# Sharing the rank comparisons of a bucket sort between VectorE and ScalarE, with one PSUM bank for the ranks

## What was changed

Of the four tiles of a step, VectorE compares the first two only. ScalarE compares the other two, tile by tile, with the function Sign: the key minus the slot's own key, whose negative is a new tile `minus` made on VectorE. A sign is -1, 0 or 1 where the comparison gave 0 or 1, so ScalarE turns the sums of those two columns into ranks when it copies them (scale 0.5, bias 63.5), and the copy is now two instructions. The spread keys lie in two PSUM tiles for each buffer (`dps` for VectorE, `aps` for ScalarE, 256 columns each). To make room, the ranks have one PSUM tile instead of two, so the rank matmuls of a step wait for the copy of the step before; and `nps`, which the end of a window uses, shares a tile with `stp`, which the beginning uses, so the first matmul of a window waits for `mask_set` of the window before.

```diff
@@ -1437,23 +1437,23 @@
         sb, ps, sem = scope(nc, ctx, k)
         lin = sb("bs_lin", 2 * B.cols, BF16)
         srow, sel = sb("bs_srow", P, BF16, NT + 1), sb("bs_sel", NT * P, BF16, NT + 1)
-        shift, one, slot, key = sb("bs_shift", P, BF16), sb("bs_one", 1, BF16), sb("bs_slot", 1), sb("bs_key", NT)
+        shift, one, slot, key, minus = sb("bs_shift", P, BF16), sb("bs_one", 1, BF16), sb("bs_slot", 1), sb("bs_key", NT), sb("bs_minus", NT)
         lt = [sb(f"bs_lt{r}", GE, BF16) for r in range(R.size)]
         rk = [sb(f"bs_rk{r}", G, BF16) for r in range(R.size)]
         oh = [sb(f"bs_oh{r}", GE, BF16) for r in range(R.size)]
         sd, lst, ends = sb("bs_sd", 2 * NT, BF16), sb("bs_lst", B.cols, BF16), sb("bs_ends", NT, BF16)
         differs = sb("bs_differs", NT, BF16)
         rows, mask = sb("bs_rows", P, BF16, 2 * NT), sb("bs_mask", P, F32, NT)
-        stp, rtp, nps = ps("bs_stp", P), ps("bs_rtp", P, BF16), ps("bs_nps", NT)
-        rps = [ps(f"bs_rps{r}", G) for r in range(R.size)]
-        dps = [ps(f"bs_dps{r}", GE) for r in range(R.size)]
+        stp, rtp, rps = ps("bs_stp", P + NT), ps("bs_rtp", P, BF16), ps("bs_rps", G)
+        nps = stp[:, P:]
+        dps, aps = ([ps(f"bs_{x}{r}", GE // 2) for r in range(R.size)] for x in ("dps", "aps"))
         sps = ps("bs_sps", B.cols)
         raw_in, stored = sem("bs_raw_in", own=True), sem("bs_stored", own=True)
         step, ready, raw_free, raw_go, turned, srow_set, window_done, sd_set, rows_turned, rows_set, ends_set, mask_set, lst_set, out_go, kept, keyed = (
             sem("bs_" + x) for x in ("step", "ready", "raw_free", "raw_go", "turned", "srow_set", "window_done", "sd_set", "rows_turned",
                                      "rows_set", "ends_set", "mask_set", "lst_set", "out_go", "kept", "keyed"))
-        d_made, l_made, ranked, rk_set, oh_made, placed = ([sem(f"bs_{x}{r}") for r in range(R.size)] for x in
-                                                           ("d_made", "l_made", "ranked", "rk_set", "oh_made", "placed"))
+        d_made, l_made, a_made, ranked, rk_set, oh_made, placed = ([sem(f"bs_{x}{r}") for r in range(R.size)] for x in
+                                                           ("d_made", "l_made", "a_made", "ranked", "rk_set", "oh_made", "placed"))
         last_q = NQ - 1
         fields = sps[:, :].rearrange("p (q j f) -> p f q j", j=G, f=FQ)
 
@@ -1489,6 +1489,7 @@
                 nw = B.windows(pe, s)
                 for r in range(R.size):
                     pe.sem_inc(l_made[r], 1)
+                    pe.sem_inc(a_made[r], 1)
                     pe.sem_inc(rk_set[r], 1)
                     pe.sem_inc(placed[r], 1)
                 pe.sem_inc(srow_set, 1)
@@ -1497,25 +1498,30 @@
                     half = (w & 1) * B.cols
                     pe.wait_ge(raw_in, w * 16 + 16)
                     pe.wait_ge(srow_set, w + 1)
-                    nc.tensor.matmul(stp[0:NT, :], lin[:, bass.ds(half, NT)], k["ident_b"][:, :], start=True, stop=True).then_inc(turned, 1)
+                    pe.wait_ge(mask_set, w + 1)
+                    nc.tensor.matmul(stp[0:NT, 0:P], lin[:, bass.ds(half, NT)], k["ident_b"][:, :], start=True, stop=True).then_inc(turned, 1)
                     for q in range(NQ + 2):
                         if q < NQ:
                             r = R.slot(q)
                             pe.wait_ge(l_made[r], R.before(w, q) + 1)
+                            pe.wait_ge(a_made[r], R.before(w, q) + 1)
                             if q == 0:
                                 pe.wait_ge(srow_set, w + 2)
                             for j in range(G):
                                 t = q * G + j
-                                last = nc.tensor.matmul(dps[r][:, j * P:(j + 1) * P], sel[:, t * P:(t + 1) * P], srow[:, :],
+                                into = (dps if j < 2 else aps)[r]
+                                last = nc.tensor.matmul(into[:, j % 2 * P:(j % 2 + 1) * P], sel[:, t * P:(t + 1) * P], srow[:, :],
                                                         start=True, stop=True)
                             last.then_inc(d_made[r], 1)
                         if 1 <= q <= NQ:
                             p = q - 1
                             r = R.slot(p)
                             pe.wait_ge(l_made[r], R.before(w, p) + 2)
-                            pe.wait_ge(rk_set[r], R.before(w, p) + 1)
+                            pe.wait_ge(a_made[r], R.before(w, p) + 2)
+                            before = R.slot(p - 1 if p else last_q)
+                            pe.wait_ge(rk_set[before], R.before(w, p - 1) + 2 if p else R.done(w, before) + 1)
                             for j in range(G):
-                                last = nc.tensor.matmul(rps[r][:, j:j + 1], lt[r][:, j * P:(j + 1) * P], one[:, :], start=True, stop=True)
+                                last = nc.tensor.matmul(rps[:, j:j + 1], lt[r][:, j * P:(j + 1) * P], one[:, :], start=True, stop=True)
                             last.then_inc(ranked[r], 1)
                         if q >= 2:
                             p = q - 2
@@ -1531,7 +1537,7 @@
                     pe.wait_ge(sd_set, w + 1)
                     pe.wait_ge(mask_set, w + 1)
                     nc.tensor.transpose(rtp[0:2 * NT, :], sd[:, :], k["ident_b"][:, :]).then_inc(rows_turned, 1)
-                    nc.tensor.matmul(nps[:, :], shift[:, :], sd[:, 0:NT], start=True, stop=True).then_inc(rows_turned, 1)
+                    nc.tensor.matmul(nps, shift[:, :], sd[:, 0:NT], start=True, stop=True).then_inc(rows_turned, 1)
 
             @block.scalar
             def _(act):
@@ -1540,12 +1546,23 @@
                 act.wait_ge(ready, 1)
                 with act.Fori(0, nw) as w:
                     act.wait_ge(turned, w + 1)
-                    nc.scalar.copy(srow[0:NT, :], stp[0:NT, :]).then_inc(srow_set, 1)
-                    for q in range(NQ):
-                        r = R.slot(q)
-                        act.wait_ge(ranked[r], R.before(w, q) + 1)
-                        act.wait_ge(oh_made[r], R.before(w, q) + 1)
-                        nc.scalar.copy(rk[r][:, :], rps[r][:, :]).then_inc(rk_set[r], 1)
+                    nc.scalar.copy(srow[0:NT, :], stp[0:NT, 0:P]).then_inc(srow_set, 1)
+                    act.wait_ge(keyed, w + 1)
+                    for q in range(NQ + 1):
+                        if q < NQ:
+                            r = R.slot(q)
+                            act.wait_ge(d_made[r], R.before(w, q) + 1)
+                            act.wait_ge(rk_set[r], R.before(w, q) + 1)
+                            for j in range(2, G):
+                                last = nc.scalar.activation(lt[r][:, j * P:(j + 1) * P], aps[r][:, (j - 2) * P:(j - 1) * P], ACT.Sign,
+                                                            bias=minus[:, q * G + j:q * G + j + 1])
+                            last.then_inc(a_made[r], 1)
+                        if q >= 1:
+                            r = R.slot(q - 1)
+                            act.wait_ge(ranked[r], R.before(w, q - 1) + 1)
+                            act.wait_ge(oh_made[r], R.before(w, q - 1) + 1)
+                            nc.scalar.activation(rk[r][:, 2:], rps[:, 2:], ACT.Copy, bias=(P - 1) / 2.0, scale=0.5)
+                            nc.scalar.copy(rk[r][:, 0:2], rps[:, 0:2]).then_inc(rk_set[r], 1)
                     act.wait_ge(placed[R.slot(last_q)], R.before(w, last_q) + 2)
                     act.wait_ge(kept, w + 1)
                     act.wait_ge(rows_turned, w * 2 + 2)
@@ -1584,15 +1601,16 @@
                 with dve.Fori(0, nw) as w:
                     half = (w & 1) * B.cols
                     dve.wait_ge(raw_in, w * 16 + 16)
-                    nc.vector.tensor_scalar(key[:, :], lin[:, bass.ds(half, NT)], slot[:, 0:1], None, ALU.add).then_inc(keyed, 1)
-                    dve.wait_ge(keyed, w + 1)
+                    nc.vector.tensor_scalar(key[:, :], lin[:, bass.ds(half, NT)], slot[:, 0:1], None, ALU.add).then_inc(step, 1)
+                    dve.wait_ge(step, w * 2 + (c.n + 1))
+                    nc.vector.tensor_scalar(minus[:, :], key[:, :], -1.0, None, ALU.mult).then_inc(keyed, 1)
                     for q in range(NQ + 1):
                         if q < NQ:
                             r = R.slot(q)
                             dve.wait_ge(d_made[r], R.before(w, q) + 1)
                             dve.wait_ge(rk_set[r], R.before(w, q) + 1)
-                            nc.vector.tensor_tensor(lt[r][:, :].rearrange("p (j e) -> p j e", j=G), dps[r][:, :].rearrange("p (j e) -> p j e", j=G),
-                                                    key[:, q * G:(q + 1) * G].unsqueeze(2).broadcast_to([P, G, P]), ALU.is_gt
+                            nc.vector.tensor_tensor(lt[r][:, 0:2 * P].rearrange("p (j e) -> p j e", j=2), dps[r][:, :].rearrange("p (j e) -> p j e", j=2),
```

(5 more changed lines are left out.)

## The program it belongs to

```python
edge_index = jnp.stack([src, dst])
x = _layernorm(x + _L0_gnn_ref(x, edge_index, ...), axis=-1)    # attention, 8 heads
x = _layernorm(x + _L1_gnn_ref(x, src, dst, ...), axis=-1)      # edge network, mean over dst
x = _layernorm(x + _L2_gnn_ref(x, edge_index, ...), axis=-1)    # normalized convolution
x = _layernorm(x + _L3_gnn_ref(x, edge_index, ...), axis=-1)    # weighted sum, two dense layers
```

## Baseline

| what | value |
|---|---|
| time, median of three executions | 12526.5 us |
| the profiled execution: its own time | 12519.42 us |
| the profiled execution: its span | 12517.4 us |
| stretch of the span that the function takes | about 1905 to 2800 us, 895 us |
| TensorE busy in that stretch | 782.74 us |
| VectorE busy in that stretch | 674.32 us |
| ScalarE busy in that stretch | 160.89 us |
| GpSimd busy in that stretch | 108.57 us |
| granted TensorE clock in that stretch | 1.00 |

### One profiled run, no edit

How to read it: one execution, slowest core, us unless ns; L and a number is a source line. 1 busy time by engine, 2 the same in 40 slices (tenths; PEclk the granted TensorE clock), 3 DMA queues, 4 the chain that set the end, 5 groups by cost and what they waited for, 6 DMA issues and landing times. The chain is left out here.

```text
span 12517.4 us, 327084 instructions
## 1 busy us (share of the span) xinstructions
PE 9130.9 (73%) x98673; PEld 7500.9 (60%) x98674; DVE 7999.5 (64%) x17416; ACT 4052.4 (32%) x8598; POOL 3351.8 (27%) x4079
## 2 busy tenths in 40 slices
PE   6134558887888546888884666666799978949997
PEld 5132225654777445888883555555439965649995
DVE  7487777775999655555554223222468887788884
ACT  0131001111333112454542222222477855623331
POOL 0000001110000002555554777777302213300000
PEclk9999999999999557999996777777899989979995
DMA  1100000001444111232322333333574420000000
GB/s 35 12 0 5 4 4 10 11 11 63 162 162 162 49 34 66 104 107 104 107 89 68 105 105 104 105 105 104 166 249 139 147 88 5 5 2 3 3 3 10
DMA packets 528598, 882.55 MB, mean 71 GB/s; under 512 B 133583, under 2 KB 220718, under 8 KB 528547
## 3 DMA queue, kind: packets, MB, share of 16 engines
q1 hardware_dynamic: 436531, 758.17, 18.2%
q0 software_dynamic: 62592, 122.00, 4.2%
q10 hardware_dynamic: 29424, 1.83, 0.2%
HBM read 735.15 MB, written 146.54 MB: 70 GB/s over the span
## 5 line engine op out<-in xcount | busy, mean ns | idle before, releaser
L2376 POOL DMA_INDIRECT e_row<-r_table,e_idx x1760 | 1663.9, 945 | 684.5 <-issue 485.2
L2421 PE MATMUL e_ps<-ident,e_row 128*128 128x128 f32 x3520 | 1052.8, 392 | 461.0 <-issue 457.4
L1778 DVE COPY e_idx<-gather_d 128x4 uint32 (+1 forms) x444 | 90.6, 204 | 1557.2 <-ACT e_s L2441 1556.2
L2421 PEld LDWEIGHTS e_ps<-ident,e_row 128*128 128x128 f32 x3520 | 749.5, 263 | 514.4 <-issue 510.4
L2317 POOL TENSOR_TENSOR acc<-acc,m_sum 128x544 f32<-128x544 f32 (+1 forms) x637 | 811.0, 1273 | 599.0 <-ACT m_sum L2280 438.5
L2189 DVE TENSOR_TENSOR m_msg<-m_vps,m_msg 128x512 f32<-128x512 f32 x637 | 440.5, 692 | 634.2 <-PE m_vps L2230 540.6
L2424 PE MATMUL e_ps<-e_ohT,p_part 128*128 128x128 bf16 x5280 | 750.4, 265 | 0.0
L2230 PE MATMUL m_vps<-m_vb,m_oht 128*128 128x128 bf16 x7644 | 587.4, 232 | 207.3 <-POOL m_over L2301 207.3
L2254 PE MATMUL m_sps<-m_msg,m_oh 128*128 128x136 f32 x5096 | 732.6, 289 | 0.0
L2441 ACT COPY e_s<-e_ps 128x512 f32<-128x512 f32 x440 | 257.5, 585 | 1406.6 <-PE e_ps L2424 1398.3
L1361 PE MATMUL sp_out_x<-x,sp_adj_x 128*128 128x128 f32 x4802 | 661.9, 281 | 0.0
(11 more groups left out here) (537 smaller groups left out, 21822.1 us busy)
## 6 DMA issues: line engine op xcount, KB each, us to landing
s_rows<-bucket_rows SPq DMA_DIRECT2D x148, 768.0 KB, 4.1
m_rows<-bucket_rows SPq DMA_DIRECT2D x148, 768.0 KB, 4.1
e_edges<-e_s SPq DMA_DIRECT2D x440, 256.0 KB
f_e<-e_edges SPq DMA_DIRECT2D x440, 256.0 KB, 3.1
o_e<-e_edges SPq DMA_DIRECT2D x440, 256.0 KB, 2.7
s_rows<-bucket_rows SPq DMA_DIRECT2D x49, 1024.0 KB, 5.3
m_rows<-bucket_rows SPq DMA_DIRECT2D x49, 1024.0 KB, 5.4
e_row<-r_table,e_idx POOLq DMA_INDIRECT x1760
```

The source lines that it names most:

```text
L2376: nc.gpsimd.indirect_dma_start(row[u][:, j * D:(j + 1) * D], None, table, bass.IndirectOffsetOnAxis(ap=idx[u][:, j:j + 1], axis=0)).then_i ...
L2421: nc.tensor.matmul(eps[u][:, j * P:(j + 1) * P], row[u][:, j * D:(j + 1) * D], k["ident"][:, :], start=True, stop=False)
```

## On the chip

Change in run time: +0.6%.

The changed kernel took 12605.76 us (median of eight executions, 12593.6 to 12613.82) against 12526.72 us for eight of the kernel before, 79 us more: a ratio of 1.006 with a 95% interval of 1.0049 to 1.0071. The profiled execution took 12606.94 us, with a span of 12605.3 us.

The account below looks back on a forecast made before the run. The prediction took a closed loop of two steps, 2.32 us, to bound the sort; 30 us in the loop and 10 us at the window's edge made some 25 to 40 us slower, so 12552 us, range 12480 to 12620 us.

Parts of the forecast that it names:

- the pace is set by a closed loop of two steps: Bucket sort: five points from comparison through one-hots, placing and key matmuls to the comparison two steps on take 2.32 us.
- the one-hots would wait for ScalarE: Sort loop: one-hots start at 0.72 instead of 0.61 us, stretching two steps by about 0.1 us, 30 us over 49 windows.
- the single rank bank would cost little: Sort steps: sharing one rank bank costs little, since the rank matmuls stay ahead of the placing matmuls.
- the wait for the mask would move the next window by 0.35 us: Window's edge: the first matmul now waits for the mask, about 0.35 us more a window.
- the shorter first comparison would give 0.25 us a window back: Window's edge: VectorE's shorter first comparison gives about 0.25 us back against the wait for the mask.
- the second rank copy would add 0.1 us at a window's end: Window's end: the second rank copy adds 0.1 us; the edge's terms together make 0.2 us a window, 10 us.
- a second function on ScalarE would cost nothing: ScalarE in the sort: using a second table function should cost nothing.
- The way to the other side: Sort loop: ScalarE finishes within 0.61 us, placing about 0.2 us shorter, 0.15 off each step, 12445 us; faster by over 0.2%: 0.26.

## Looking back

### Why the prediction was right in its direction and short in its size

The change made the kernel 79 us slower, 12605.76 us against 12526.72. The main cause is that ScalarE stands on the loop that sets the pace of this sort. There ranks have to be copied by ScalarE before VectorE can make one-hots of them, and the copies came to stand behind two signs of 364 ns each. The time from a comparison to the one-hots grew from 0.61 to 0.77 us, and the loop of two steps from 2.32 to 2.50 us. With one sign for each step in place of two, three tiles left to VectorE and the waits and banks of the change kept, that time was 0.51 us, the loop 2.24 us and the kernel 12525.55 us, 7 us over the kernel before on that chip instead of 79. The second cause is the wait at the edge of a window: undone alone it took the loss from 79 to 49 us, and put alone into the kernel before it cost 29 us.

The prediction was 12552 us, with a range of 12480 to 12620 us and a chance of 0.45 for slower by over 0.2%. The range held the measured time, but the forecast shift of 25 us was a third of the measured one. Point by point:

- **That the pace is set by a closed loop of two steps, and not by how busy VectorE is.** Right. VectorE's comparison shrank by 0.27 us a step, and nothing of it reached the end. The other three legs of the loop (one-hots to placing, placing to keys, keys to comparison) kept their lengths within 0.02 us. VectorE's comparison does lie on the loop where ScalarE is not later: with one sign a step it took 0.56 us in place of 0.69, and the one-hots started after 0.51 us in place of 0.61.
- **That the one-hots would wait for ScalarE, starting 0.72 us after the comparison.** Right in its mechanism and too small in a term. Two signs were estimated to start 0.16 us apart, at the 0.258 us of a plain copy; they take 0.364 us each and start 0.26 us apart. The leg is 0.77 us and the loop 2.50 us, where the estimate makes 2.42. Between the third comparison of a window and the thirteenth lie five such loops, 12.42 us where it was 11.55: 0.87 us a window, 43 us in all, where 30 were forecast. The signs read a bias from a tile: without it a sign took 0.274 us, the two started about 0.18 us apart and the leg was 0.60 us. The Trainium skill, on the page "ScalarE: Activation LUTs" in the section "What ACT_TABLE_LOAD costs", gives 280 ns + 0.833 ns for each column with a bias from a tile, 93 ns less without, and an overlap of 93 ns between instructions in a row. By that page an estimate for a sign of 128 columns is 387 ns, 294 ns without the bias, and a start every 294 ns with it. The trace has 364 and 274 ns, and with the bias a start every 260 ns: the step for the bias is there (90 ns), both durations are some 20 ns shorter, and the start to start is 34 ns shorter.
- **That the single rank bank would cost little.** Right: the kernel before with a single rank bank took 12517.26 us, against 12518.18 for the kernel before on the same chip.
- **That the wait for the mask would move the next window by 0.35 us, 17 us in all.** The mechanism was right and the size was off: the traces have 0.63 us a window, 31 us, and the two runs that undid or added this wait alone measured 30 and 29 us. After the mask is ready TensorE still needs 0.35 us until its opening matmul starts; before, that time ran while the mask was being made.
- **That the shorter first comparison would give 0.25 us a window back, 12 us in all.** This step failed. ScalarE takes the signs of the first two steps, 1.14 us in a row, before its first rank copy, so the first one-hots start 1.93 us after the first key matmul, against 1.89 before. By the third comparison the window is 0.03 us behind the kernel before, 2 us in all, in place of 0.25 us ahead.
- **That the second rank copy would add 0.1 us at a window's end, 5 us in all.** Right in its size: 0.08 us, 4 us. No run left this copy out alone.
- **That a second function on ScalarE would cost nothing.** Right: the profile of the changed kernel has no table load in this stretch.
- **The way to the other side**, in which the placing matmuls run 0.2 us shorter: they did not; the leg from placing to keys stayed at 0.50 to 0.51 us in the mean in every run.

The terms as the traces have them add up: 42.7 us in the loop, 30.8 at the edge, 3.8 at the end and 1.7 at the start are 79.0 us. As forecast they were 30, 17, 5 and -12, which is 40, and the predicted time took the low end, 25 us over the kernel before, with the remark that the loop could also come out unchanged. The 39 us between 40 and 79 are 13 in the loop (the price of a sign), 14 at the edge (the wait) and 14 at the start (the time that was not given back), less 1 at the end.

### What to carry to other kernels

Before work is handed to an engine with much idle time, find the instructions of that engine that others wait for, and count what will stand ahead of them in its queue. ScalarE was busy for 161 of 895 us here, and two signs a step, 0.62 us together, still made it the limit, because its rank copies lie on the loop; one sign a step did not, nor did two shorter ones of 0.45 us together. No run put the rank copies ahead of the signs, so what that order gives is open. One sign a step with the wait at the edge undone as well would come out about 20 us below the kernel before; this is worked out from the separate runs and was not run. And a bank that is freed by sharing it across the two ends of a loop body makes a new wait there, 30 us in all here. With the tile shared with the ranks instead, which are first written a few matmuls later, the stretch from the read-out to the key matmuls took 1.71 us, as in the kernel before.

### What the runs showed of the hardware that was not expected

- ScalarE, the function Sign, 128x128 from PSUM to bf16: 364 ns with a bias read from a tile, 274 ns without; two in a row 0.62 and 0.45 us.
- A wait that ends late costs more than its own length. From the end of the mask (2262.06) to the start of the opening matmul (2262.41) lie 0.35 us in the changed kernel; two register instructions of 36 and 46 ns stand between that wait and the matmul, since its operand's address depends on the window. What the rest of the 0.35 us is, no run tells.
- The granted clock in the records made no difference to this function. Views of 1905 to 2785 us, the kernel before and then the kernel with one rank bank (busy us of PE, PEld, DVE, ACT, POOL, the granted clock, the DMA share and GB/s):

```profile
1905.00:2785.00 880.00, 775.50 (x7721) 560.63 (x7721) 668.10 (x1456) 159.00 (x920) 106.35 (x192) 1.00 0.04 11
```

```profile
1905.00:2785.00 880.00, 775.84 (x7724) 560.75 (x7724) 668.41 (x1456) 159.34 (x920) 106.49 (x192) 0.50 0.04 11
```

One is at 1.00 (2.4 GHz) and the other at 0.50 (1.2 GHz), with the same windows of 18.10 us and the same busy time of TensorE. In the execution with one rank bank the record was 1.00 up to 60 us, fell between 60 and 65 us, where TensorE did nothing, and stayed at 0.50 through the stretches behind it, in which TensorE was busy for 43 of 50 us (100 to 150 us) and 86 of 100 us (200 to 300 us). The profile of the changed kernel fell at the same place and was at 0.50 through the sort. The kernel before had the same idle stretch and the same work behind it and stayed at 1.00, so what TensorE did does not tell them apart. Three of the ten listed executions of the changed kernel had a mean clock of 0.765 to 0.782 and the others 0.885 to 0.888, at the same times (12598.98, 12599.91 and 12606.94 us among 12593.6 to 12613.82). So the drop from 0.886 to 0.766 between the profiles of the kernel before and of the changed one is not where the 79 us went. Whether the engine or only the record was at half speed, these runs can't say; the Trainium skill, "TensorE: Matmul & The Clock Gate", section "Seeing it yourself", warns that on trn2 such events in a trace have been observed to be unreliable.
